# Moving operand of the mode-mixing matmuls: from columns 128 bytes apart to columns side by side

**Profiler page.** One profiled execution on the slowest core, in us unless ns is written; L12 is line 12 of the kernel. 1 busy time (PEld: TensorE's weight loads), 2 busy tenths in 40 slices (PEclk: granted clock), 3 DMA queues, 4 the chain that ended last, 5 costly groups with the idle time before them and its releaser, 6 DMA issues. The chain is left out here.

```text
span 5975.8 us, 192820 instructions
## 1 busy us (share of the span) xinstructions
PE 5432.6 (91%) x75424; PEld 4915.4 (82%) x75424; DVE 4316.1 (72%) x6707; ACT 3483.7 (58%) x6349; POOL 2377.4 (40%) x2566
## 2 busy tenths in 40 slices
PE   8989989899899898998974999999999999996888
PEld 6778778777777777777764999999999999996888
DVE  7868878788687787887866777777777777762323
ACT  6757757577476675765732666666666666652222
POOL 6747747477475574764720222222222222210000
PEclk9999999999899999999986999999999999998989
DMA  1131121311212213113141222121212121219999
GB/s 51 55 89 55 58 87 51 93 48 56 89 55 69 76 48 97 48 55 90 55 145 57 63 64 64 62 66 60 69 58 69 57 70 56 70 50 348 348 347 317
DMA packets 587637, 562.23 MB, mean 94 GB/s; under 512 B 15092, under 2 KB 540276, under 8 KB 574196
## 3 DMA queue, kind: packets, MB, share of 16 engines
q1 hardware_dynamic: 587124, 554.87, 28.6%
HBM read 286.38 MB, written 268.44 MB: 93 GB/s over the span
## 5 line engine op out<-in xcount | busy, mean ns | idle before, releaser
L1177 DVE TENSOR_TENSOR Ml<-ring,Mh 128x1024 f16<-128x1024 f32 x1024 | 1230.2, 1222 | 546.8 <-ACT Mh L1144 546.7
L1144 ACT ACTIVATE Mh<-ring 128x1024 f16<-128x1024 f32 x1024 | 1027.7, 1023 | 420.2 <-PE ring L1080 412.2
L243 POOL TENSOR_TENSOR Y<-Yf,Y 128x532 f16<-128x532 f32 x1024 | 1210.7, 1196 | 133.0 <-ACT Y L477 90.7
L1079 PE MATMUL ring<-wcur,b_hi 128*128 128x128 f16 x8192 | 1006.8, 219 | 85.0 <-POOL wcur L1034 74.5
L1080 PE MATMUL ring<-wcur,b_lo 128*128 128x128 f16 x8192 | 1005.7, 219 | 0.0
L1079 PEld LDWEIGHTS ring<-wcur,b_hi 128*128 128x128 f16 x8192 | 800.2, 99 | 113.1 <-POOL wcur L1034 74.6
L277 PE MATMUL ring<-uth,A 128*128 128x266 f16 x6144 | 821.7, 284 | 34.9 <-issue 18.5
L1080 PEld LDWEIGHTS ring<-wcur,b_lo 128*128 128x128 f16 x8192 | 802.0, 98 | 29.7
L1091 PE MATMUL ring<-xs,Mh 128*128 128x32 f16 x8192 | 783.3, 219 | 1.0 <-DVE Ml L1177 1.0
L1093 PE MATMUL ring<-xs,Ml 128*128 128x16 f16 x8192 | 778.3, 208 | 0.6 <-issue 0.6
L277 PEld LDWEIGHTS ring<-uth,A 128*128 128x128 f16 x6144 | 614.6, 100 | 195.6 <-issue 31.2
(11 more groups left out here) (138 smaller groups left out, 9592.4 us busy)
## 6 DMA issues: line engine op xcount, KB each, us to landing
xb<-in_x SPq DMA_DIRECT2D x128, 512.0 KB, 4.4
x<-x1b SPq DMA_DIRECT2D x64, 1024.0 KB, 6.3
spec<-sp_out SPq DMA_DIRECT2D x256, 256.0 KB, 2.6
xin<-spec SPq DMA_DIRECT2D x128, 512.0 KB, 6.4
fd<-ft SPq DMA_DIRECT2D x128, 512.0 KB, 4.0
F<-fd SPq DMA_DIRECT2D x8, 8192.0 KB, 27.6
xq<-x SPq DMA_DIRECT2D x128, 512.0 KB, 5.3
out<-xq SPq DMA_DIRECT2D x64, 1024.0 KB, 8.2
```

The lines of the kernel that those rows point to most:

```text
L243: pool.tensor_tensor(Y[:, e, 1, m], Yf[:, m], Y[:, e, 0, m], ALU.subtract).then_inc(e_yl, 1)
L1079: pe.matmul(o, b_hi[:, z, 8 * u + k, :], wcur[:, z, 0, :], start=True, stop=False)
L1144: act.activation(hi, ps, ACT.Copy).then_inc(e_hi, 1)
L1177: dve.tensor_tensor(lo, ps, hi, ALU.subtract).then_inc(e_lo, 1)
```

**Old kernel.**

| what | value |
|---|---|
| time, median of three | 5974.37 us |
| profiled execution, its time / its span | 5977.58 / 5975.8 us |
| PE, PEld, DVE, ACT, POOL busy, share of the span | 91%, 82%, 72%, 58%, 40% |
| in 3500 to 3600 us (middle stage): PE, DVE, ACT, POOL busy | 99.55, 73.69, 62.63, 22.50 us |
| granted TensorE clock in that stretch | 1.00 |
| one step of the middle stage, start to start of the first conversion of x (3539.97 and 3573.07 us) | 33.10 us |
| GpSimd's two conversions of one half of x, mean | 1037 and 2132 ns |
| wait of GpSimd for TensorE ahead of the next copy of wcur | 16.00 us |

**Task.**

```python
def _contract_tt(xf, a, b, c, d):
    ac = _c(a)[0]; bc = _c(b); cc = _c(c); dc = _c(d)[..., 0]
    o1 = jnp.einsum('jxk,ky,bcxy->jbcxy', cc, dc, xf)
    return jnp.einsum('oi,icj,jbcxy->boxy', ac, bc, o1)
...
x_ft = jnp.fft.rfft2(x)
out1 = _contract_tt(x_ft[:, :, :MODES1, :MODES2], a1, b1, c1, d1)
out2 = _contract_tt(x_ft[:, :, -MODES1:, :MODES2], a2, b2, c2, d2)
...
x = x + _L1_conv_ref(_gn(x), ...)
```

**Change tried.** The tile `xs` gets another order of its dimensions: the mode column `y` stands ahead of half, real/imaginary and image, in place of behind them. For one mode column the 32 fp16 values that TensorE streams are then 64 contiguous bytes; before, neighbours were 64 elements of 2 bytes apart. GpSimd's conversions read `xin` in the new order (innermost over images, 128 fp32 elements apart) and write `xs` in runs of 16 elements; before, both sides ran innermost over the 64 mode columns. Counts of instructions, sizes and semaphores are as before.

```diff
-        xs = sb("xs", [128, 2, 2, 2, B, MODES], F16)
+        xs = sb("xs", [128, 2, MODES, 2, 2, B], F16)
...
-                src = xin[:, z].rearrange("p b r y -> p r b y")
+                src = xin[:, z].rearrange("p b r y -> p y r b")
...
-                pool.tensor_copy(xs[:, z, 0], src).then_inc(x_hi[z], 1)
+                pool.tensor_copy(xs[:, z, :, 0], src).then_inc(x_hi[z], 1)
...
-                pool.tensor_tensor(xs[:, z, 1], src, xs[:, z, 0], ALU.subtract).then_inc(x_cv[z], 1)
+                pool.tensor_tensor(xs[:, z, :, 1], src, xs[:, z, :, 0], ALU.subtract).then_inc(x_cv[z], 1)
...
-                    pe.matmul(o, Mh[:, z, y, :], xs[:, z, :, :, :, y].rearrange("p v r b -> p (v r b)"),
+                    pe.matmul(o, Mh[:, z, y, :], xs[:, z, y].rearrange("p v r b -> p (v r b)"),
                               start=True, stop=False)
-                    mm = pe.matmul(o[:, 0:16], Ml[:, z, y, :], xs[:, z, 0, :, :, y].rearrange("p r b -> p (r b)"),
+                    mm = pe.matmul(o[:, 0:16], Ml[:, z, y, :], xs[:, z, y, 0].rearrange("p r b -> p (r b)"),
                                    start=False, stop=True)
```

**Forecast.** TensorE, busy 99.55 of 100 us, bounds the middle stage. Blocks give 3.6 to 4.0 us a step, waits take back about 1; 2.6 to 3.0 over 64 steps is 165 to 190 us, 170 counted: 5805 us, range 5750 to 5885.

**Outcome.** Faster: a run takes 3.3% less time than it did.

The kernel takes 5778.06 us (median, 5770.33 to 5784.71) against 5973.82 us of the kernel before, measured beside it: 0.9667 of its time, 95% interval 0.9653 to 0.9682. The forecast was 5805 us. The profiled execution spans 5776.2 us against 5975.8, and its phases 1 and 3 look as before; the difference is the middle stage's.

A forecast was written before the change was run, and what follows sets the result against it.

The forecast's parts named there:

- apply was held by its stride and not by its weight loads: Middle stage, apply matmuls: 43.8 ns each against 28 to 30.5 elsewhere, put down to moving columns 128 bytes apart.
- What a matmul falls to, 28 to 30 ns: Apply matmuls with columns side by side: 28 to 30 ns each, 14 to 15.8 ns less on 256 matmuls.
- the term of 3.6 to 4.0 us a step: Gain from 256 faster apply matmuls in each 33.1 us step of the middle stage.
- the cost is the same whether 32 or 16 columns stream: Apply block of 32 matmuls: 43.8 ns each, whether they stream 32 or 16 columns.
- TensorE's two waits for `Ml`: At units 15 and 1, some 0.23 us each; both grow by about 0.45 to 0.5 us, about 1 us a step.
- queueing on VectorE: Middle stage: VectorE's load rises from 74 to some 81 per cent and may take a little more of the gain.
- 170 us counted of the 165 to 190: Middle stage: 2.6 to 3.0 us a step over 64 steps gives 165 to 190 us; 170 us counted.
- GpSimd's conversions may take twice as long unnoticed: Conversions may take twice their 3.2 us, off the path, as GpSimd waits 16.0 us for TensorE each step.
- The way to the slower side: Weight loads cost the 44 ns; longer conversions slow VectorE's evictions by a tenth, some 20 us, 5995 us; slower 0.04.

**Why the prediction was right, and where it missed.**

The main cause of the 196 us is the distance between the columns that `apply` streams. With the kernel before changed in nothing but that read, 32 and 16 neighbouring elements in place of elements 128 bytes apart, it took 5778.5 us beside 5982.3 us for the kernel before (0.9654), as the whole change does (5778.1 us, 0.9667), and its step of the middle stage is the same 29.93 us. With the new layout and the new conversions but the read back at 128 bytes it took 1.0008 of the time before (0.9998 to 1.0018), with the step at 33.10 us as before. The block of 32 `apply` matmuls fell from 1.40 to 0.80 us, and TensorE, 99.5% busy in that stage, had nothing to hide it behind.

- **That apply was held by its stride and not by its weight loads: right.** This step compared its 43.8 ns a matmul with 28 to 30.5 ns for other matmuls of the same trace with as large weights and contiguous columns. Reading an anomaly against neighbours in the same trace, rather than from the share of busy time, is what found it: a page with TensorE at 91% shows no fault.
- **What a matmul falls to, 28 to 30 ns: mis-sized.** It is 25.2 ns, so the term of 3.6 to 4.0 us a step is 4.7 to 4.8 us. The neighbours had 20 and 64 to 69 columns; those of 64 to 69 are no measure of a floor, since at the rate of the build matmuls (128 columns in 55.5 ns, 0.43 ns a column) their columns alone fill 28 to 30 ns. The Trainium skill, "TensorE: Matmul & The Clock Gate", section "Back-to-back issue gap", gives about 25 ns for 1 to 64 columns; this trace agrees with 25.2 ns, for 32 and 16 columns alike.
- **That the cost is the same whether 32 or 16 columns stream: wrong.** It was read from equal distances of starts. With only the 32-column matmuls spread out the block took 1.32 us, with only the 16-column ones 0.85, of 0.80 with neither. The long one carries nearly all of it: about 1.8 ns a column, against a floor of 25.2 ns a matmul. Yet in the first of these blocks too, where the costs work out at 57 and 25 ns, the recorded starts stand nearly evenly, 30 to 50 ns apart and mostly 40. In a dense stream starts give the mean of several matmuls, not each one's cost. The sum did not suffer, as it used the mean.
- **That TensorE's two waits for `Ml`, ahead of build units 15 and 1, grow by 0.45 to 0.5 us each, about 1 us a step: right mechanism, a little small.** Unit 15 must wait until ScalarE and VectorE have read unit 13 out of the PSUM pair that both use. The chain from the end of unit 13 to unit 15 is 2.54 us before and after; the block in its middle lost 0.6 us and the wait went from 0.24 to 0.84. At unit 1, which reuses the pair of unit 15, 0.60 us came back too, 0.37 in the wait and 0.23 in a gap of issue at the loop's end that the same chain covers (0.89 + 1.04 + 0.61 = 2.54). That it is this chain and not VectorE's load is shown at unit 15 by moving the apply block behind unit 12 to behind unit 13: the wait fell to 0.28 us, the step by 0.56 us, and the kernel took 5743.8 us where it took 5778.5 with the read alone changed. At unit 1 a block of 1.49 us in place of 0.81 left a wait of 0.16, by the same sum.
- **A third place was missed.** Ahead of the first `out` block TensorE now waits 0.36 us each step for `pout`, 0.39 us with its longer start, where it never waited before. It is a chain of the same kind: from the end of unit 5 over its `Mh`, its `Ml` and the last apply block's addition to the first `out` matmul it takes 2.94 us, and TensorE's work in between fell from 3.19 to 2.59. In two other kernels the wait is there with a last block of 0.80 us and not with one of 1.38. The forecast had left up to 20 us for queueing on VectorE. That this stood about for the missed wait, 0.39 us over 63 steps or 25 us, was luck.
- **Together:** 4.75 us from the blocks less 1.2 and 0.39 is 3.16 us a step, 199 us, where 2.6 to 3.0 had been summed, and 170 us counted of the 165 to 190. The larger gain and the larger give-back partly cancel, which no step foresaw; the forecast of 5805 us was 27 us too high.
- **That GpSimd's conversions may take twice as long unnoticed: right.** 1.04 and 2.13 us became 1.97 and 2.72, and it still waits 13.7 us for TensorE in each step. The way to the slower side had been that the weight loads set the 44 ns and that longer conversions slow VectorE's evictions by a tenth. Neither held: the matmuls fell to 25.2 ns with the same weight loads, and the evictions took 1222 ns before and 1223 after.

**What to carry to other kernels.**

Look at what a short matmul costs from start to start beside other matmuls of the same trace; where it is far above them, look at how its moving operand lies. Put columns that one matmul streams side by side, at least four fp16 in a run (in matmuls of 16 and 32 columns runs of four cost what whole ones do), and let an engine with idle time, here GpSimd with 16 us a step, pay for the order. When a piece of work between the write and the reuse of a buffer shrinks, list each such reuse: the chain's length less what is left in between is the new wait, and moving one apply block from unit 12 to unit 13, into the gap, gave 35 us more here. The same holds for work that only covered an eviction: the wait for `pout` came in that way.

**What the runs showed of the hardware.**

- The matmuls' times fit a cost of the moving columns by visits to another 16 bytes of the partition, 1.7 to 2.0 ns each at the full clock, that shows only above 25.2 ns a matmul: 2 and 4 bytes apart cost nothing, 8 bytes 28.7 ns a matmul, 16 bytes 46.5, 128 and 130 bytes 43 (means of matmuls of 32 and 16 columns). The Trainium skill, "SBUF — State Buffer", section "Door 1: The DMA port swizzle", speaks of 16-byte cachelines that need two hits each for full bandwidth. The runs agree with the size of the line. They differ on two hits: with two columns in each line (8 bytes apart, or runs of two) a matmul still took 28.7 and 27.4 ns, and only with four did it come down to 25.2.
- The Trainium skill, in the same place, lets 8 bf16 be a distance for free. Here a distance of 8 fp16 elements was, with that of 16, the dearest of all, 1.49 us a block against 0.81; the measurement decides. Why 16 and 32 bytes are dearer than 64 and more stays open.
- GpSimd's cast of 1024 elements went from 1037 to 1966 ns and its subtraction from 2132 to 2719 when the fp32 source was read 512 bytes apart and the result written in runs of 16. The runs don't separate the read's part from the write's.
